# DeepFM on one core: biases, high parts, tile boundaries, first tile and tail put in other places

## The chip, the cores and the metric

The kernel runs on one core of a Trainium2 chip. The metric is the device time of one execution in microseconds (us). Three timed executions of the kernel before gave 153.31, 154.13 and 154.99 us; the median, 154.13 us, is the number to compare with.

## The reference

A DeepFM model on a batch of 512 samples with 13 numeric fields and 26 categorical fields (12500 entries each, 64 numbers per entry and one linear weight):

```python
lin = bias + x_num @ w_num + lin_cat[fid, x_cat].sum(axis=1)
vn = x_num[:, :, None] * v_num[None, :, :]
vc = v_cat[fid, x_cat]
v = jnp.concatenate([vn, vc], axis=1)
sum_v = v.sum(axis=1)
interactions = 0.5 * (sum_v * sum_v - (v * v).sum(axis=1)).sum(axis=1, keepdims=True)
deep_in = jnp.concatenate([x_num, vc.reshape(vc.shape[0], -1)], axis=1)
h = relu(deep_in @ W1 + b1); h = relu(h @ W2 + b2); h = relu(h @ W3 + b3)   # 1024, 512, 256 wide
return lin + interactions + (h @ Wo + bo)
```

## The kernel before

The batch is cut into 4 tiles t of 128 samples, the 1664 embedding columns into 13 chunks c of 128 (two fields each). "(t,c)" below is chunk c of tile t. Every product is made of three matmuls of float32r parts: a number is split into a high part (a copy with fewer bits) and a low part (the number minus its high part), and high·high, high·low and low·high are added up.

GpSimd (POOL) fetches the rows: two indirect DMAs per chunk, 104 in all, in the order of tiles and chunks (L225). One buffer `g` holds the 13 chunks of one tile; the DMA for (t,c) waits until (t-1,c) has been turned, squared and summed (L217 to L222).

TensorE (PE) runs an order written by hand. For each chunk, `step(t, c)` does two matmuls of 512 columns with `x_hi` and `w_hi` (`layer1_a`, L583), turns the next chunk's rows into `xt_ps` by a transpose (`turn_rows`, L574; this waits for the rows), then two with `w_lo` and two with `x_lo` (`layer1_b`, L590 and L593). `layer1_last` (L604 to L608) does a tile's last chunk, one half of the 1024 outputs at a time. Layers 2 and 3 of tile t-1 stand between the steps of tile t: `turn_hidden1` (L642), `layer2` in two halves (L650 to L659), `turn_hidden2` (L668), `layer3` (L677 to L691). The biases b2 and b3 come in as a matmul with a selector `pick` (L650, L691). `result_row` (L703, L705) turns one tile's sums into a row. During tile 0 and four steps of tile 1, `twin(i)` (L566) copies the high part of weight block i into PSUM by two matmuls with an identity, so that VectorE can subtract it from the raw block: `low_part` (L371). `numeric_terms` (L626, L628) makes the numeric fields' share of all four tiles at one place in tile 0.

ScalarE (ACT) makes the high parts of the weights (`high_part`, L234), of each turned chunk (`x_high`, L241), of the hidden layers (L271, L280) and of the numeric inputs (L256), the squares (L251) and relu of one half of layer 1 (L267) and of layer 2 (L276). VectorE (DVE) makes the low parts (L371, L376, L398, L416), the field sums (L404), relu of the other half (L412), the interaction terms (L428 to L441), the last dot product (L445) and the row numbers (L358 to L365). At its start it clears `hidden` (L453), and then makes the row numbers of tile 0, for which the first gather waits.

SyncE (SP) issues all other transfers. The raw weights go through a ring of 4 buffers; block i is fetched when both low parts of block i-4 exist (L183). Four copies of the numeric inputs (L192) and the constants (L194) go out early, between the fetches of blocks 2 and 3 and behind block 3.

A step is this:

```python
layer1_a(t, c)          # 2 matmuls, needs x_hi of (t,c)
turn_rows(t, c + 1)     # transpose, needs the rows of (t,c+1)
layer1_b(t, c)          # 4 matmuls, the last two need x_lo of (t,c)
```

Of the kernel before, what the change touches and what calls it, by code (L numbers as in the profile page):

```python
# [1 line left out]

# [7 lines left out]
I32 = mybir.dt.int32  # L10
ALU = mybir.AluOpType
# [5 lines left out]
ROW = K + 1  # L17
BATCH = 512
# [16 lines left out]

W1_ITEMS, W2_ITEMS, W3_ITEMS = CHUNKS, (H1 // P) * H2 // H1, (H2 // P) * H3 // H1
ITEMS = W1_ITEMS + W2_ITEMS + W3_ITEMS
RING = 4
SLOTS = 4
# [6 lines left out]
def deepfm_kernel(nc, x_cat, table, numeric, row_consts, weights, out):  # L46
    with ExitStack() as ctx:
# [10 lines left out]
        wrap = sb("wrap", [P, TILES * FIELDS])  # L58
# [6 lines left out]
        raw = sb("raw", [P, RING, H1])  # L65
        w_hi = sb("w_hi", [P, ITEMS, H1], F32R)
        w_lo = sb("w_lo", [P, ITEMS, H1], F32R)
        num_r = sb("num_r", [P, NCOLS], F32R)
# [10 lines left out]
        junk_fm = sb("junk_fm", [P, K], BF16)  # L79
# [11 lines left out]
        deep = sb("deep", [P, TILES])  # L91

# [6 lines left out]
        out_row = raw[0:1, 0, 0:BATCH]  # L99
# [6 lines left out]
        twin_ps = [ht_ps[0], ht_ps[1], acc2]  # L106

# [3 lines left out]
        raw_in = [sem(f"raw_in{s}") for s in range(RING)]  # L111
# [9 lines left out]
        twin_made = sem("twin_made")  # L121
        lo_made = sem("lo_made")
# [6 lines left out]
        xhi_done = sem("xhi_done")  # L129
# [19 lines left out]
        acc3_free = sem("acc3_free")  # L149
        deep_done = sem("deep_done")  # L150
        row_turned = sem("row_turned")
# [4 lines left out]

        def xt(n):
            return xt_ps[n % 2][:, 0:P]

        def xt_rows(n):  # L160

            return xt_ps[n % 2][0:1, P:2 * P]

        def embeddings(j):
            c0, c1 = chunks_of(j)
            return g[:, c0:c1, 1:1 + 2 * K]

        def linear(j):
            c0, c1 = chunks_of(j)
            return g[:, c0:c1, 0:2 * ROW:2 * ROW - 1]  # L170
# [4 lines left out]
        @block.sync  # L175
        def _(sp):
            by_tile = x_cat.rearrange("(t p) f -> p t f", p=P)

            def weight(i):
                if i >= RING:  # L180

                    sp.wait_ge(lo_made, 2 * (i - RING + 1))
                sp.dma_start(raw[:, i % RING, :], weights[i]).then_inc(raw_in[i % RING], 16)  # L183

            sp.dma_start(cat[:, 0, :], x_cat[0:P, :]).then_inc(cat_in[0], 16)
            weight(0)
            weight(1)
            sp.dma_start(cat[:, 1:TILES, :], by_tile[:, 1:TILES, :]).then_inc(cat_in[1], 16)
            weight(2)
            sp.wait_ge(num_zeroed, 1)  # L190
            for k in range(P // STACK):
                sp.dma_start(hidden[k * STACK:k * STACK + NROWS, :], numeric).then_inc(num_in, 16)  # L192
            weight(3)
            sp.dma_start(consts[:, :], row_consts).then_inc(consts_in, 16)  # L194
            for i in range(RING, ITEMS):
                weight(i)

            flat = out.rearrange("b o -> o b")
            sp.wait_ge(result_done, LAST)
            sp.dma_start(flat[:, 0:LAST * P], out_row[:, 0:LAST * P]).then_inc(stored, 16)  # L200
            sp.wait_ge(result_done, TILES)
            sp.dma_start(flat[:, LAST * P:BATCH], out_row[:, LAST * P:BATCH]).then_inc(stored, 16)
            sp.wait_ge(stored, 32)
# [27 lines left out]
        def _(act):  # L231
            def high_part(i):
                act.wait_ge(raw_in[i % RING], 16 * (i // RING + 1))
                act.activation(w_hi[:, i, :], raw[:, i % RING, :], ACT.Copy).then_inc(hi_made, 1)  # L234

            def x_high(t, c):
# [4 lines left out]
                act.activation(x_hi[:, n % SLOTS, :], xt(n), ACT.Copy).then_inc(xhi_done, 1)  # L241

            def squares(t, j):
# [7 lines left out]
                act.activation(junk_sq[:, 0:(c1 - c0) * P], embeddings(j), ACT.Square,  # L251
                               accum_out=sq_sum[:, t % 2, j:j + 1]).then_inc(squared, 1)

            def numeric_high():
                act.wait_ge(num_in, 64)
                act.activation(num_r[:, :], hidden[:, :], ACT.Copy).then_inc(num_hi_made, 1)  # L256
# [3 lines left out]
            def numeric_squares():  # L260

                act.wait_ge(num_lo_made, 3)
# [11 lines left out]
            def hidden2_relu(t):  # L274
                act.wait_ge(l2_done, t + 1)
                act.activation(h2, acc2[:, :], ACT.Relu).then_inc(relu2, 1)  # L276

            def hidden2_high(t):
                act.wait_ge(h2t_done, t + 1)
                act.activation(h2t_hi[:, :, :], ht_ps[0][:, :], ACT.Copy).then_inc(h2hi_done, 1)  # L280
# [5 lines left out]
            for c in range(CHUNKS):  # L286
                x_high(0, c)
                if c + 2 <= W1_ITEMS + 1:
                    high_part(c + 2)
                if c % 2 or c == CHUNKS - 1:  # L290
                    squares(0, c // 2)
                if c == 4:
                    numeric_high()
                if c == 7:
# [3 lines left out]
            x_high(1, 0)  # L298
            high_part(15)
# [17 lines left out]
            for c in range(8, CHUNKS):
# [563 lines left out]
```

## Time and profile before

| | us |
|---|---|
| median of the three timed executions | 154.13 |
| the profiled execution, its own time | 156.15 |
| its span, first to last instruction | 154.3 |
| PE busy | 136.5 |
| POOL busy (104 gathers and a few set-up instructions) | 99.9 |
| DVE busy | 77.8 |
| ACT busy | 57.9 |

The profiled execution took 156.15 us; 1.85 us of it lie outside the span. Times in the views are counted from the span's start. PE's busy time includes overlaps between matmuls, so what one matmul costs in a dense stretch is read from the distance between starts. The mean granted clock of TensorE was 0.989 of full speed.

### The profile page before, as it was taken

The page shows a single profiled execution, that of the slowest core. Times are in us where ns is not written, and L with a number is a line of the kernel's source. Part 1 is how long each engine was busy: PE and PEld are TensorE (multiplying, and loading weights), DVE is VectorE, ACT ScalarE, POOL GpSimd, SP SyncE. Part 2 cuts the span into 40 slices and gives each one's busy share as a digit, 9 for nine tenths or more (in the row PEclk, how much of TensorE's full clock was granted, in tenths as well). Part 3 has the DMA queues.
Part 4 walks back from the last instruction along what each step waited for, and adds up shares of the span by engine and source line. Part 5 has one row for each costly group of instructions (what it writes and reads, how often), then busy time and mean ns, then how long its engine had stood idle before and what let it go on. Part 6 is the DMA issues. An engine that isn't in the chain of part 4 may idle for free.

```text
span 154.3 us, 2072 instructions
## 1 busy us (share of the span) xinstructions
PE 136.5 (88%) x661; PEld 106.5 (69%) x661; DVE 77.8 (50%) x216; ACT 57.9 (38%) x153; POOL 99.9 (65%) x111
## 2 busy tenths in 40 slices
PE   0302999879999999999999999999999999999994
PEld 0102777547786776779777788877777788776992
DVE  4050487997579789213345334343456233343712
ACT  4501568576347642132235114222431322234120
POOL 3777777777777777777777777777777777500000
PEclk9999999999599999999999999999999999999999
DMA  4999686977768633333243343421433333300000
GB/s 113 345 133 303 110 216 192 304 246 195 194 165 226 211 27 29 25 26 30 27 28 27 31 26 26 28 27 26 28 30 26 28 30 26 26 5 4 0 0 0
DMA packets 6750, 13.66 MB, mean 89 GB/s; under 512 B 2578, under 2 KB 2708, under 8 KB 6740
## 3 DMA queue, kind: packets, MB, share of 16 engines
q0 software_dynamic: 3328, 3.47, 25.0%
q1 hardware_dynamic: 3412, 10.07, 21.2%
q8 instruction: 5, 0.08, 0.2%
q14 instruction: 5, 0.04, 0.1%
HBM read 13.53 MB, written 0.00 MB: 88 GB/s over the span
## 4 chain that ended last, share of the span: by engine, by line
PE 70%; DVE 15%; DMA 9%; issue 3%; ACT 1%; POOL 1%; DVEq 0%
PE acc L593 12%; PE acc L590 12%; PE acc L583 12%; DMA g<-in_table,rows 6%; DVE w_lo L371 5%; PE acc L659 4%; PE xt_ps L574 3%; PE acc L655 3%; PE acc L656 3%; DMA raw<-in_weights 3%; PE ht_ps L566 2%; DVE hidden L412 2%; DVE field_sum L404 2%; PE acc L677 1%; DVE num_r L376 1%
## 5 line engine op out<-in xcount | busy, mean ns | idle before, releaser
L225 POOL DMA_INDIRECT g<-in_table,rows x104 | 99.1, 953 | 33.2 <-issue 28.0
L241 ACT ACTIVATE x_hi<-xt_ps 128x128 fp32r<-128x128 f32 x52 | 14.3, 275 | 70.6 <-PE xt_ps L574 70.5
L398 DVE TENSOR_TENSOR x_lo<-xt_ps,x_hi 128x128 fp32r<-128x128 f32 x52 | 15.0, 288 | 46.5 <-ACT x_hi L241 46.5
L590 PE MATMUL acc<-w_lo,x_hi 128*128 128x512 f32 x96 | 35.2, 448 | 0.0
L593 PE MATMUL acc<-w_hi,x_lo 128*128 128x512 f32 x96 | 31.3, 408 | 1.4 <-DVE x_lo L398 1.4
L583 PE MATMUL acc<-w_hi,x_hi 128*128 128x512 f32 x96 | 31.4, 409 | 0.6 <-DVE hidden L412 0.3
L593 PEld LDWEIGHTS acc<-w_hi,x_lo 128*128 128x128 f32 x96 | 18.4, 194 | 6.7 <-DVE x_lo L398 2.4
L583 PEld LDWEIGHTS acc<-w_hi,x_hi 128*128 128x128 f32 x96 | 18.0, 194 | 5.3 <-ACT x_hi L241 1.0
L234 ACT ACTIVATE w_hi<-raw 128x1024 fp32r<-128x1024 f32 x18 | 19.0, 1053 | 6.1 <-DMA raw<-in_weights 6.1
L574 PE MATMUL xt_ps<-ident,g 128*128 128x128 f32 x52 | 14.6, 281 | 7.2 <-DMA g<-in_table,rows 7.2
L590 PEld LDWEIGHTS acc<-w_lo,x_hi 128*128 128x128 f32 x96 | 14.9, 196 | 4.9 <-issue 1.1
L371 DVE TENSOR_TENSOR w_lo<-raw,ht_ps 128x512 fp32r<-128x512 f32 x24 | 15.8, 679 | 4.3 <-PE ht_ps L566 4.3
L404 DVE TENSOR_REDUCE field_sum<-g 128x64 f32<-128x256 f32 (+1 forms) x28 | 15.8, 565 | 0.0
L566 PE MATMUL ht_ps<-w_hi,ident_r 128*128 128x512 f32 x24 | 9.8, 452 | 6.0 <-ACT w_hi L234 6.0
L574 PEld LDWEIGHTS xt_ps<-ident,g 128*128 128x128 f32 x52 | 7.6, 145 | 10.3 <-DMA g<-in_table,rows 7.9
L251 ACT ACTIVATE junk_sq<-g 128x256 bf16<-128x256 f32 (+1 forms) x28 | 11.0, 393 | 0.1
L566 PEld LDWEIGHTS ht_ps<-w_hi,ident_r 128*128 128x128 f32 x24 | 4.9, 211 | 7.1 <-issue 5.9
L655 PE MATMUL acc<-w_hi,h1t_hi 128*128 128x512 f32 x24 | 9.6, 401 | 0.0
L371 DVE TENSOR_TENSOR w_lo<-raw,acc 128x512 fp32r<-128x512 f32 x12 | 8.2, 681 | 2.8 <-PE acc L566 2.8
L656 PE MATMUL acc<-w_lo,h1t_hi 128*128 128x512 f32 x24 | 9.5, 396 | 0.0
L659 PE MATMUL acc<-w_hi,h1t_lo 128*128 128x512 f32 x24 | 6.7, 400 | 0.1
L416 DVE TENSOR_TENSOR h1t_lo<-ht_ps,h1t_hi 128x512 fp32r<-128x512 f32 x8 | 5.4, 690 | 1.7 <-ACT h1t_hi L271 1.4
(99 smaller groups left out, 154.9 us busy)
## 6 DMA issues: line engine op xcount, KB each, us to landing
raw<-in_weights SPq DMA_DIRECT2D x18, 512.0 KB, 4.5
g<-in_table,rows POOLq DMA_INDIRECT x104, 3.4
hidden<-in_numeric SPq DMA_DIRECT2D x4, 108.1 KB, 7.2
consts<-in_row_consts SPq DMA_DIRECT2D x1, 129.0 KB, 10.8
cat<-in_x_cat SPq DMA_DIRECT2D x1, 39.0 KB, 7.0
cat<-in_x_cat SPq DMA_DIRECT2D x1, 13.0 KB, 1.7
out<-raw SPq DMA_DIRECT2D x1, 1.5 KB
out<-raw SPq DMA_DIRECT2D x1, 0.5 KB
```

Of the source, the lines that this page charges most:

```text
L225: pool.indirect_dma_start(g[:, c, a * ROW:(a + 1) * ROW], None, table, bass.IndirectOffsetOnAxis(rows[:, t, 2 * c + a:2 * c + a + 1], 0))\
L234: act.activation(w_hi[:, i, :], raw[:, i % RING, :], ACT.Copy).then_inc(hi_made, 1)
L241: act.activation(x_hi[:, n % SLOTS, :], xt(n), ACT.Copy).then_inc(xhi_done, 1)
L371: dve.tensor_tensor(w_lo[:, i, cols], raw[:, i % RING, cols], twin_ps[d % 3][:, :], ALU.subtract).then_inc(lo_made, 1)
L398: dve.tensor_tensor(x_lo[:, n % SLOTS, :], xt(n), x_hi[:, n % SLOTS, :].bitcast(F32), ALU.subtract).then_inc(xlo_done, 1)
L404: dve.tensor_reduce(field_sum[:, t % 2, j, 0:K], embeddings(j).rearrange("p c (a k) -> p k c a", a=2), AX.XY, ALU.add).then_inc(summed, 1)
L566: pe.matmul(twin_ps[d % 3][:, :], ident_r[:, :], w_hi[:, i, a * HALF:(a + 1) * HALF], start=True, stop=True).then_inc(twin_made, 1)
L574: pe.transpose(xt(n), g[:, c, 1:1 + P], ident[:, :]).then_inc(xt_done, 1)
L583: pe.matmul(acc[:, :], x_hi[:, n % SLOTS, :], w_hi[:, c, w], start=(c == 0), stop=False)
L590: pe.matmul(acc[:, :], x_hi[:, n % SLOTS, :], w_lo[:, c, w], start=False, stop=False)
L593: mm = pe.matmul(acc[:, :], x_lo[:, n % SLOTS, :], w_hi[:, c, w], start=False, stop=False)
L655: pe.matmul(acc2[:, :], h1t_hi[:, c, :], w_hi[:, i, w], start=False, stop=False)
```

## The change

The gathers on GpSimd stay as they are, 104 in the same order with the same waits. What is changed:

- **First transfers.** SP issues the row numbers' input, blocks 0 to 2, the rest of the row numbers' input, block 3. Blocks 4 to 17 are issued by ACT, each behind an `x_high`; the numeric inputs (three copies in place of four) and constants by ACT at chunks 4 to 6 of tile 0. DVE clears `hidden` behind the first row numbers. At chunks 3 and 5 the transpose goes behind `layer1_b` of the chunk before (`SLOW_ROWS`).
- **Numeric work** is split by columns over chunks 7 to 10 of tile 0; `numeric_terms` goes tile by tile, one at the end of tile 0 and one in each of the first three steps of tile 1.
- **Twins.** For blocks 14 to 17 ACT writes the second half's twin into PSUM; PE makes the first half's alone.
- **Biases.** For tiles 0 to 2, b2 and b3 are added by DVE (`hidden2_bias`, `deep_sum`); relu of layer 2 moves into the split of the turned layer 2.
- **High parts** of the turned chunks from (1,4) on are made by DVE (`tensor_copy` in `x_low`), but for each tile's first and the last tile's last two. The ring of `x_hi` has 3 slots in place of 4.
- **Tile boundaries.** `first_step` sets one half's matmuls between the two halves' transposes of the hidden layer; layer 2 comes behind it.
- **Results** of tiles 0 to 2 are turned together in the last tile.
- **Tail.** The last chunk's transpose comes behind all of chunk 11; the bias matmuls of layer 2 come right behind it; relu, transposes and splits of the last hidden layer go by quarters; the bias of layer 3 comes inside layer 3.

```diff
+SHARED = W1_ITEMS + 1
+SLOTS = 3
+SLOW_ROWS = [3, 5]
+ACT_HIGH = [(n // CHUNKS, n % CHUNKS) for n in range(CHUNKS + 4)]
+ACT_HIGH += [(t, 0) for t in range(2, TILES)] + [(LAST, CHUNKS - 2), (LAST, CHUNKS - 1)]
+DVE_HIGH = [(t, c) for t in range(TILES) for c in range(CHUNKS) if (t, c) not in ACT_HIGH]
...
         def _(act):
+            def weight(i):
+                act.wait_ge(lo_made, 2 * (i - RING + 1))
+                act.dma_start(raw[:, i % RING, :], weights[i]).then_inc(raw_in[i % RING], 16)
...
             def high_part(i):
                 act.wait_ge(raw_in[i % RING], 16 * (i // RING + 1))
                 act.activation(w_hi[:, i, :], raw[:, i % RING, :], ACT.Copy).then_inc(hi_made, 1)
+                if i >= SHARED:
+                    act.wait_ge(lo_made, 2 * i - 2)
+                    act.activation(act_twins[i % 2][:, :].bitcast(F32R), raw[:, i % RING, HALF:H1], ACT.Copy)\
+                       .then_inc(act_twin_made, 1)
...
             for c in range(CHUNKS):
                 x_high(0, c)
+                weight(c + RING)
                 if c + 2 <= W1_ITEMS + 1:
                     high_part(c + 2)
+                if c == 4:
+                    act.wait_ge(num_zeroed, 1)
+                    numeric_stacks(0, 1)
+                if c == 5:
+                    numeric_stacks(1, 3)
+                if c == 6:
+                    act.dma_start(consts[:, :], row_consts).then_inc(consts_in, 16)
...
+            act.wait_ge(l1_half0, TILES)
+            for q in range(2):
+                act.activation(h1[:, quarter(q)], acc1[0][:, quarter(q)], ACT.Relu).then_inc(relu1a, 1)
+            for q in range(4):
+                act.wait_ge(h1t_done, 2 * LAST + q + 1)
+                act.activation(h1t_hi[:, 2 * q:2 * q + 2, :], quarter_ps[q][:, 0:QUARTER], ACT.Copy)\
+                   .then_inc(h1hi_done, 1)
...
             def x_low(t, c):
                 n = t * CHUNKS + c
-                dve.wait_ge(xhi_done, n + 1)
+                if (t, c) in DVE_HIGH:
+                    dve.wait_ge(l1_done, n - SLOTS + 1)
+                    dve.wait_ge(xt_done, n + 1)
+                    dve.tensor_copy(x_hi[:, n % SLOTS, :], xt(n)).then_inc(xhi_dve, 1)
+                x_high_made(dve, t, c)
...
+            def hidden2_bias(t):
+                dve.wait_ge(l2_done, t + 1)
+                dve.wait_ge(biases_in, 16)
+                dve.tensor_tensor(h2, acc2[:, :], biases[:, 0:H2], ALU.add).then_inc(relu2, 1)
...
             def deep_sum(t):
                 dve.wait_ge(l3_done, t + 1)
-                dve.scalar_tensor_tensor(junk_h3[:, :], acc3[:, 0:H3], 0.0, consts[:, 0:H3],
+                h3 = acc3[:, 0:H3]
+                if t < LAST:
+                    dve.tensor_tensor(biased3, h3, biases[:, H2:H2 + H3], ALU.add).then_inc(bias3_added, 1)
+                    dve.wait_ge(bias3_added, t + 1)
+                    h3 = biased3
+                dve.scalar_tensor_tensor(junk_h3[:, :], h3, 0.0, consts[:, 0:H3],
...
+            def first_step(t, turn=None):
+                n = t * CHUNKS
+                x_high_made(pe, t, 0)
+                for a, relu in enumerate((relu1a, relu1b)):
+                    acc, w = halves[a]
+                    pe.wait_ge(relu, t)
+                    pe.matmul(acc[:, :], x_hi[:, n % SLOTS, :], w_hi[:, 0, w], start=True, stop=False)
+                    pe.matmul(acc[:, :], x_hi[:, n % SLOTS, :], w_lo[:, 0, w], start=False, stop=False)
+                    if a == 0:
+                        turn_rows(t, 1)
+                        if turn:
+                            turn()
+                pe.wait_ge(xlo_done, n + 1)
+                for acc, w in halves:
+                    mm = pe.matmul(acc[:, :], x_lo[:, n % SLOTS, :], w_hi[:, 0, w], start=False, stop=False)
+                mm.then_inc(l1_done, 1)
```

Three places of the new order. PE at the boundary from tile 1 to tile 2, before:

```order
L604 MATMUL acc_1<-w_hi,x_hi 128x512
L605 MATMUL acc_1<-w_lo,x_hi 128x512
L608 MATMUL acc_1<-w_hi,x_lo 128x512
L574 MATMUL xt_ps<-ident,g 128x128
L642 MATMUL ht_ps<-ident,hidden 128x128 x8
L650 MATMUL acc<-num_r 128x512
L655 MATMUL acc<-w_hi,h1t_hi 128x512
```

and now:

```order
L746 MATMUL acc_1<-w_hi,x_lo 128x512
L696 MATMUL xt_ps<-ident,g 128x128
L775 MATMUL ht_ps<-ident,hidden 128x128 x4
L706 MATMUL acc_0<-w_hi,x_hi 128x512
L707 MATMUL acc_0<-w_lo,x_hi 128x512
L696 MATMUL xt_ps<-ident,g 128x128
L775 MATMUL ht_ps<-ident,hidden 128x128 x4
L706 MATMUL acc_1<-w_hi,x_hi 128x512
L707 MATMUL acc_1<-w_lo,x_hi 128x512
L714 MATMUL acc_0<-w_hi,x_lo 128x512
L714 MATMUL acc_1<-w_hi,x_lo 128x512
L786 MATMUL acc<-w_hi,h1t_hi 128x512
```

The eight transposes of the hidden layer are parted, the new tile's first six matmuls stand around the second four and ahead of layer 2, and the bias matmul L650 is gone. PE at the last chunk of the last tile, before:

```order
L583 MATMUL acc_0<-w_hi,x_hi 128x512
L583 MATMUL acc_1<-w_hi,x_hi 128x512
L574 MATMUL xt_ps<-ident,g 128x128
L590 MATMUL acc_0<-w_lo,x_hi 128x512
L590 MATMUL acc_1<-w_lo,x_hi 128x512
L593 MATMUL acc_0<-w_hi,x_lo 128x512
L593 MATMUL acc_1<-w_hi,x_lo 128x512
L604 MATMUL acc_0<-w_hi,x_hi 128x512
```

and now:

```order
L731 MATMUL acc_0<-w_hi,x_lo 128x512
L731 MATMUL acc_1<-w_hi,x_lo 128x512
L696 MATMUL xt_ps<-ident,g 128x128
L929 MATMUL acc<-num_r 128x256
L929 MATMUL xt_ps<-num_r 128x256
L742 MATMUL acc_0<-w_hi,x_hi 128x512
L743 MATMUL acc_0<-w_lo,x_hi 128x512
```

The last transpose stands behind chunk 11's last matmul, and only the two short bias matmuls (L929) stand between it and the chunk's own matmuls. ACT in tile 0, chunks 4 and 5, before:

```order
L241 ACTIVATE x_hi<-xt_ps 128x128
L234 ACTIVATE w_hi<-raw 128x1024
L256 ACTIVATE num_r<-hidden 128x1730
L257 ACTIVATE junk_h,v_sq<-hidden 32x64
L241 ACTIVATE x_hi<-xt_ps 128x128
L234 ACTIVATE w_hi<-raw 128x1024
L251 ACTIVATE junk_sq,sq_sum<-g 128x256
```

and now:

```order
L283 ACTIVATE x_hi<-xt_ps 128x128
L260 DMA raw<-in_weights 128x1024
L271 ACTIVATE w_hi<-raw 128x1024
L266 DMA hidden<-in_numeric 16x1730
L283 ACTIVATE x_hi<-xt_ps 128x128
L260 DMA raw<-in_weights 128x1024
L271 ACTIVATE w_hi<-raw 128x1024
L266 DMA hidden<-in_numeric 16x1602
L266 DMA hidden<-in_numeric 16x1730
L293 ACTIVATE junk_sq,sq_sum<-g 128x256
```

ACT now issues the weight fetch between `x_high` and `high_part`, and waits there for the low parts that free the buffer; the numeric transfers are new here, and the wide numeric copy (L256) has left.

## Rows read from the trace of the kernel before

**Rows 1.** Page, part 2: the span in 40 slices; one digit is tenths
```profile
POOL 3777777777777777777777777777777777500000
```

**Rows 2.** Timeline, POOL: first and last gather (start, length, what, idle before)
```profile
3.43 1.10 POOL L225 DMA_INDIRECT g<-in_table,rows  x1 [1.77 <-DVE rows L365]
...
132.95 0.94 POOL L225 DMA_INDIRECT g<-in_table,rows  x1 [0.30 <-issue]
```

**Rows 3.** Tile g: time to landing of gathers issued at 131.7 and 132.95
```profile
DMA to landing us min/median/max: 2.4/2.9/3.3
```

**Rows 4.** Timeline, PE: rows turned for (0,0), (1,0) and (3,12)
```profile
14.34 0.47 PE L574 MATMUL xt_ps<-ident,g 128*128 128x128 f32 x1 [7.18 <-DMA g<-in_table,rows]
...
48.93 0.27 PE L574 MATMUL xt_ps<-ident,g 128*128 128x128 f32 x1
...
139.05 0.27 PE L574 MATMUL xt_ps<-ident,g 128*128 128x128 f32 x1
```

**Rows 5.** Chain that ended last, in order of time: start, length, what
```profile
4.83 9.46 DMA g<-in_table,rows
...
76.56 0.46 PE acc L583 x2
...
145.22 0.47 PE acc L798 x4
```

**Rows 6.** Timeline, PE: numeric terms of two tiles; one result row
```profile
36.99 0.38 PE L628 MATMUL acc<-v_sq,hidden 32*128 32x1 f32 x2
...
37.53 0.38 PE L628 MATMUL acc<-v_sq,hidden 32*128 32x1 f32 x2
...
78.37 0.27 PE L574 MATMUL xt_ps<-ident,g 128*128 128x128 f32 x1
...
79.10 0.74 PE L590 MATMUL acc<-w_lo,x_hi 128*128 128x512 f32 x2
```

**Rows 7.** Timeline: boundary from tile 2 to tile 3
```profile
111.51 0.27 PE L574 MATMUL xt_ps<-ident,g 128*128 128x128 f32 x1
...
111.67 0.42 PEld L642 LDWEIGHTS ht_ps<-ident,hidden 128*128 128x128 f32 x4 [0.24 <-ACT hidden L267]
...
111.88 0.28 ACT L241 ACTIVATE x_hi<-xt_ps 128x128 fp32r<-128x128 f32 x1 [0.27 <-PE xt_ps L574]
...
112.46 0.42 PEld L642 LDWEIGHTS ht_ps<-ident,hidden 128*128 128x128 f32 x4 [0.37 <-DVE hidden L412]
```

**Rows 8.** Timeline: tail
```profile
140.10 0.39 PE L604 MATMUL acc<-w_hi,x_hi 128*128 128x512 f32 x1
...
146.94 0.63 PE L798 MATMUL acc<-w_hi,h1t_lo 128*128 128x256 f32 x4
...
147.60 0.39 ACT L344 ACTIVATE hidden<-acc 128x256 f32<-128x256 f32 x1 [3.87 <-PE acc L798]
```

**Rows 9.** Timeline: DVE beside POOL, at the start, at 29 and at 44
```profile
1.17 1.50 DVE L453 MEMSET hidden<- 128x1730 f32 x1 [1.17 <-PEq L874]
...
1.37 0.29 POOL L211 TENSOR_SCALAR_AFFINE_SELECT ident<-ident 128x128 f32<-128x128 f32 x1 [0.16 <-POOL ident L209]
...
29.42 1.29 DVE L376 TENSOR_TENSOR num_r<-hidden,num_r 64x1090 fp32r<-64x1090 f32 x1
...
29.81 1.72 POOL L225 DMA_INDIRECT g<-in_table,rows  x1 [0.30 <-issue]
...
44.31 0.94 POOL L225 DMA_INDIRECT g<-in_table,rows  x1 [0.30 <-PE xt_ps L574]
...
44.63 0.43 DVE L382 COPY num_terms<-acc 128x268 f32<-128x268 f32 x1
```

**Rows 10.** Page, part 6, and tile raw for the issue at 5.03: landing
```profile
raw<-in_weights SPq DMA_DIRECT2D x18, 512.0 KB, 4.5
...
DMA to landing us min/median/max: 10.9/10.9/10.9
```

**Rows 11.** Windows: PE busy (x), PEld, DVE, ACT, POOL, granted clock, DMA, GB/s
```profile
39.00:42.00 3.00, 3.00 (x9) 2.28 (x10) 2.13 (x5) 1.04 (x2) 2.09 (x4) 0.55 0.71 220
```

More of the change, by code:

```diff
@@ L231, in _, with numeric_stacks @@
         def _(act):
+            def weight(i):
+                act.wait_ge(lo_made, 2 * (i - RING + 1))
+                act.dma_start(raw[:, i % RING, :], weights[i]).then_inc(raw_in[i % RING], 16)
+            def numeric_stacks(k0, k1):
+                for k in range(k0, k1):
+                    n = NSEL0 if k == 1 else NCOLS
+                    act.dma_start(hidden[k * STACK:k * STACK + NROWS, 0:n], numeric[:, 0:n])\
+                      .then_inc(num_in, 16)
             def high_part(i):
@@ L339, in _ @@
[L339 to L341 removed]
+            squares(1, 4)
+            squares(1, 5)
+            squares(1, 6)
+            hidden1_relu(1)
+            x_high(2, 0)
+            hidden1_high(1, 0)
+            hidden1_high(1, 1)
+            squares(2, 0)
+            hidden2_high(1)
+            squares(2, 1)
+            squares(2, 2)
+            squares(2, 3)
+            squares(2, 4)
+            squares(2, 5)
+            squares(2, 6)
@@ new lines, in turn_hidden1 @@
+            def turn_hidden1(t, a):
+                pe.wait_ge((relu1a, relu1b)[a], t + 1)
+                if t == 0:
+                    pe.wait_ge(lo_made, 2 * ITEMS)
+                elif a == 0:
+                    pe.wait_ge(h2lo_done, t)
+                else:
+                    pe.wait_ge(h1lo_done, 2 * t)
+                for c in range(4):
+                    mm = pe.transpose(ht_ps[a][:, c * P:(c + 1) * P],
+                                      h1[:, a * HALF + c * P:a * HALF + (c + 1) * P], ident[:, :])
+                mm.then_inc(h1t_done, 1)
@@ L672, in _, with layer3_high @@
             i3 = W1_ITEMS + W2_ITEMS
-            def layer3_high(chunks):
+            def layer3_high(chunks, first=False):
                 for c in chunks:
                     w = slice(c * H3, (c + 1) * H3)
-                    pe.matmul(acc3[:, 0:H3], h2t_hi[:, c, :], w_hi[:, i3, w], start=False, stop=False)
+                    pe.matmul(acc3[:, 0:H3], h2t_hi[:, c, :], w_hi[:, i3, w], start=(first and c == 0),
+                              stop=False)
                     pe.matmul(acc3[:, 0:H3], h2t_hi[:, c, :], w_lo[:, i3, w], start=False, stop=False)
@@ L829, in _ @@
             layer3_low(range(0, 2), False)
+            pe.matmul(acc3[:, 0:H3], pick, num_r[:, H2:H2 + H3], start=False, stop=False)
             pe.wait_ge(h2hi_done, TILES + 1)
```

449 lines of the change are left out of this document (248 added, 201 removed).

## The prediction

> **What bounds the kernel now.** First the page's part 2. POOL stands at 7 tenths in nearly every slice and stops around slice 35 [rows 1]: it is a stream without a gap. The timeline of POOL shows it: first gather at 3.43, last at 132.95 [rows 2]. That is 103 steps in 129.5 us, 1.257 us each, and 0.30 of each is the gap ahead of an issue [rows 2]. The last gather lands 3.3 us after its issue, the longer of the two figures of that window [rows 3], so at 136.25.
>
> Then PE. Its transposes show where a tile stands: (0,0) at 14.34, (1,0) at 48.93, (3,12) at 139.05 [rows 4]. The last of them starts 2.8 us after its rows landed (139.05 - 136.25). So at the end PE is late, not the gather, but only by 2.8 us. At the start it is the other way: PE sat idle 7.18 us for the rows of (0,0) [rows 4], which landed 9.46 us after the second gather's issue at 4.83 [rows 5].
>
> So there are two chains of nearly one length, the instructions of PE and the stream of POOL, and the reader should hold on to the 2.8 us between them. The change shortens PE's chain in many places and leaves the gathers alone. Whatever PE gains ahead of (3,12), only 2.8 us of it can count. What it gains behind (3,12) counts in full.
>
> **PE between the transposes of (1,0) and (3,12).** The stretch is 139.05 - 48.93 = 90.1 us [rows 4]. In dense work two matmuls of 512 columns take 0.46 to 0.47 us, so 0.235 each, and four of 256 columns 0.47, so 0.117 each [rows 5].
> - Four twins leave PE (blocks 14 to 17): 4 x 0.235 = 0.94 less.
> - Three bias matmuls of 512 columns and three of 256: 3 x 0.235 + 3 x 0.117 = 1.06 less.
> - A result row pushes the next L590 from some 0.03 behind the transpose's start at 78.37 to 79.10 [rows 6]: 0.70. Three go, one with a single operand comes, at half of it: 2.1 - 0.35 = 1.75 less.
> - The numeric terms of three tiles come in. One tile's take 37.53 - 36.99 = 0.54 [rows 6]: 1.62 more.
> - A boundary holds 0.24 us of waiting for ACT's relu and 0.37 for DVE's [rows 7]. With six other matmuls around the second transposes both should go: 2 x 0.61 = 1.22 less, for two boundaries.
>
> In sum 90.1 - 3.35 = 86.75 us. If nothing at all were gained in tile 0, PE would reach (3,12) at 48.93 + 86.75 = 135.7, already before the rows at 136.25. So the first tile's new order, the split numeric work and the removed throttled stretch (granted clock 0.55 in 39 to 42 [rows 11]) are worth nothing to the end. They are cover: PE may start (1,0) as late as 49.5 (136.25 - 86.75) without moving the end.
>
> **The gather stream.** Its start hangs on the row numbers. DVE clears `hidden` at 1.17 to 2.67 [rows 9] and then makes them; the clear now goes behind. I take the gain as 0.1; it lies between 0 and the clear's 1.50. In the new place the clear runs beside the first gather. POOL made its identity at 1.37 to 1.66 inside the clear, in 0.29 us [rows 9], so I give that no cost; if it held the first gather, at most 1.50.
>
> One gather took 1.72 instead of 0.94 us, 0.78 more: the one at 29.81, which began while DVE's subtraction of 29.42 ran [rows 9]. That subtraction reads two SBUF operands. The change has three such subtractions of at most 546 columns (about 0.7 each, worked out from 1.29 for 1090 [rows 9]), and three dot products that now read SBUF twice. I keep 0.78 for all of them; the ends are 0 and some 3 x 0.7 = 2.1.
>
> The Trainium skill has a rule for this: "SBUF — State Buffer", section "Who interferes with whom", says that a DVE instruction with two SBUF inputs contends with a GpSimd instruction that reads SBUF, and whichever starts second waits. The gather at 29.81 agrees. By the rule alone, all six new instructions could hold one gather each, and the sum would be up to two microseconds longer.
>
> 34 casts of the turned chunks move from ACT to DVE. The nearest row is a copy from PSUM to SBUF of 268 columns, 0.43 us at 44.63, while a gather ran at its usual 0.94 [rows 9]. So I take a cast at no cost to POOL. For PE, a cast of 0.28 (ACT's time for the shape [rows 7]) has to fit between a transpose and the next step's matmuls. Four matmuls (0.94) stand there, so it is hidden. If DVE were in the middle of another job, it could cost PE a few tenths at a step, against a cover that grows with what tile 0 gains.
>
> So the last rows land at 136.25 - 0.1 = 136.15, and the transpose of (3,12) starts at about 136.2, not 139.05: **2.85 us less**, the first term.
>
> **Behind the last transpose.** Before, it starts at 139.05 and the chunk's own first matmul at 140.10 [rows 4, 8]: 1.05, filled by chunk 11's four matmuls. Now chunk 11 is done, and the way goes by ACT's copy. ACT starts 0.37 behind a transpose (111.51 to 111.88) and takes 0.28 [rows 7]; with 0.05 to PE (as from the landing at 14.29 to PE's start at 14.34 [rows 4, 5]) that is 0.70. The two bias matmuls (0.235) lie inside it. **0.35 less.**
>
> From there to the end of the first half of layer 2 it is 140.10 to 147.41 (146.94 and four times 0.117 [rows 5, 8]): 7.31 us. PE's work in it is 6 x 0.235 + 8 transposes of 0.11 (0.42 for four [rows 7]) + 2 x 0.117 + 36 x 0.117 = 6.74. The bias matmuls have left it (0.235), and the waits shrink: relu of 256 columns takes 0.39 [rows 8], so the first quarter is ready when the sixth matmul ends, and only the third quarter (DVE, behind the second half) leaves PE waiting, about 0.2; the first split leaves none. My count by the new order gives 6.7. **0.6 less.** What follows, down to the output, hangs on ACT and DVE by turns and is the same instructions; the moved bias of layer 3 falls into a wait. Nothing.
>
> **Sum.** Span 154.3 - 2.85 - 0.35 - 0.6 = 150.5; with the 1.85 us around it, 152.35 for an execution like the profiled one (156.15). That one lies 2.02 above the median of the timed runs, 154.13. If the difference carries over whole, the median becomes 150.3. If the profiled run was slow on PE's chain alone and POOL's pace is the same in all, it stays near 152.3. I take 150.7, near the first, since both chains were recorded in one way.
>
> **The rivals.**
> 1. *Before is nearer to the gathers than its trace says.* The timed runs may lack the throttled stretch [rows 11]; at 0.55 of full clock those 3 us lose about 1.4. Then PE's lead over the rows is spent before the change, and it gains little more than the tail's 0.95 and some 1.4: about 152.2. For it: the timed runs are all shorter than the profiled one. Against it: their spread, 153.3 to 155.0, is itself as large. 0.12.
> 2. *The clock falls near the end.* Once PE runs ahead, it waits about 1 us in each of the last steps (2.5 us of POOL per chunk against 1.5 of PE). The trace has a fall to 1.2 GHz, behind a stretch with small numeric matmuls [rows 6, 11]. Another such stretch of some 3 us across the tail would cost half of it, 1.5: 152.2. Against it: the mean granted clock of 0.989 leaves room for hardly more than that one fall (3 us at 0.55 take 0.9% of the span), though PE waits for some tenths at every boundary [rows 7]. 0.08.
> 3. *Slower: the weight ring on ACT.* ACT issues block c+4 only behind `x_high` of (0,c), and waits in its own queue until the block lands. From one `x_high` to the transpose four chunks on it is the landing L plus 2.7 (0.65 for the copy, 1.05 for the high part, two twins and two matmuls). With the median L of 4.5 [rows 10] a chunk takes 1.8 us, below the gathers' 2.5. The numeric copies and constants now go out in the middle of it. With the 10.9 us that block 3 took in the crowded start [rows 10], a chunk takes 3.4. With the first rows at 10 to 14.3, (0,12) is turned at 51 to 55 and (1,0) some 3.8 later, at 55 to 59. That passes 49.5 by 5 to 9 us, and the median would be 156 to 160. It decides once (1,0) comes later than 49.5, and the kernel is slower than before from about 53.3. Against it: L was 10.9 only when some 2 MB were queued. 0.08.
> 4. *The casts hold the gathers.* If each of the 34 held a gather for 0.28, the last rows would come up to 9.5 later. The copy at 44.63 speaks against it. 0.02, in the slower part too.
>
> The forecast itself has 0.70. That the change does not do what it says is no rival: the new order shows every move.
>
> **How the numbers follow.** A measurement of this kernel can tell about 1% from no change, so faster means under 152.6, slower over 155.7. The forecast's own spread (gather start 0 to 1.5 earlier, held gathers 0 to 2.1, what the median carries over) is 149.2 to 152.5; nearly all of it is faster. Of rivals 1 and 2, at 152.2, a quarter counts as faster, since their times lie near the bound, and the rest as same, so I give faster 0.74, same 0.16, slower 0.10 (rivals 3 and 4). The range, 149.2 to 153.0, takes in the first two rivals and leaves out the slow ones.
>
> **What would show it.** In the profile of the changed kernel: POOL's first gather at 3.2 to 3.4 and the last between 132 and 133.5 (right), or the last over 134 (gathers held). PE's transpose of (3,12) within 0.2 of the landing of the last rows, with a wait marked by the gather. (0,0) turned at about 10 and (1,0) at 43 to 45, hence earlier by 4 or more without any effect on the end. From (3,12) to the output 14.3 us in place of 15.25. The prediction is wrong if (3,12) is turned well after its rows have landed, or if the granted clock is at half in the last 20 us.

## The result, and the profile after

The kernel after takes 153.07 us, the median of 24 executions (152.45 to 153.56). The kernel before, run beside it, took 154.87 us (24 executions, 153.31 to 157.19). The gain is 1.8 us, 1.2% by the medians. Without the executions that ran over 1.5% longer than the fastest of their kernel, a slower state, the ratio is 0.991, with an interval of 0.989 to 0.993: a small gain, clear of the noise, near the 1% that the prediction takes as the least that can be told from no change. The prediction was 150.7, with a range up to 153.0; the result lies 0.07 above the range.

The profiled execution of after took 152.44 us, with a span of 150.6. The prediction's sum for an execution like the profiled one was 152.35, with a span of 150.5. So the step from profile to profile came out, but in part by luck: (3,12) comes 3.2 us sooner where 2.85 were predicted, the tail gives 0.5 where 0.95 were, and the two misses cancel. The step from the profile to the median was sized wrongly. The page, parts 1, 2 and 4, of after:

```profile
span 150.6 us, 2053 instructions
...
PE 133.5 (89%) x641; PEld 102.4 (68%) x641; DVE 88.9 (59%) x255; ACT 52.2 (35%) x128; POOL 99.3 (66%) x111
...
POOL 2777777777777777777777777777777777730000
PEclk9999999999999999999999999999999999999999
...
PE 44%; POOL 30%; issue 11%; DMA 9%; DVE 4%; POOLq 1%; ACT 0%; DVEq 0%; ACTq 0%
```

POOL's slices look as in [rows 1]. New is its place in the chain that ended last: 30% of the span, by far the most of it gathers (POOL g L250 30%). In before the same line of the page reads:

```profile
PE 70%; DVE 15%; DMA 9%; issue 3%; ACT 1%; POOL 1%; DVEq 0%
```

The clock row of after has no dip. DVE's busy time rose from 77.8 to 88.9 us and ACT's fell from 57.9 to 52.2. The timeline of POOL, first and last gather, beside [rows 2]:

```profile
3.55 1.10 POOL L250 DMA_INDIRECT g<-in_table,rows  x1 [1.88 <-DVE rows L426]
...
132.39 0.94 POOL L250 DMA_INDIRECT g<-in_table,rows  x1 [0.30 <-issue]
```

The last gather lands 3.3 us after its issue, as in [rows 3], at 135.7. The timeline of PE, turned rows of (0,0), (1,0), (2,12), (3,9) to (3,12), then the first of the last chunk's matmuls and the last four of layer 2's first half, beside [rows 4, 8]:

```profile
9.84 0.48 PE L696 MATMUL xt_ps<-ident,g 128*128 128x128 f32 x1 [2.42 <-DMA g<-in_table,rows]
...
43.86 0.27 PE L696 MATMUL xt_ps<-ident,g 128*128 128x128 f32 x1
...
103.39 0.30 PE L696 MATMUL xt_ps<-ident,g 128*128 128x128 f32 x1 [0.79 <-DMA g<-in_table,rows]
...
128.63 0.30 PE L696 MATMUL xt_ps<-ident,g 128*128 128x128 f32 x1
...
130.85 0.30 PE L696 MATMUL xt_ps<-ident,g 128*128 128x128 f32 x1 [0.52 <-DMA g<-in_table,rows]
...
133.27 0.30 PE L696 MATMUL xt_ps<-ident,g 128*128 128x128 f32 x1 [0.71 <-DMA g<-in_table,rows]
...
135.85 0.30 PE L696 MATMUL xt_ps<-ident,g 128*128 128x128 f32 x1
...
136.58 0.50 PE L742 MATMUL acc<-w_hi,x_hi 128*128 128x512 f32 x1 [0.19 <-ACT x_hi L283]
...
143.12 0.64 PE L945 MATMUL acc<-w_hi,h1t_lo 128*128 128x256 f32 x4
```

In before PE waited for rows once, at the very start. Here it waits for them in tile 0 (1.79 us at (0,6), 1.07 at (0,8), 0.30 at (0,12)), catches up with the gathers again at the end of tile 2 and in the last three chunks, and turns (3,12) 0.15 us after its rows land. From there to the end it is 150.6 - 135.85 = 14.75 us, where before had 15.25.

### The profile page after: what moved, and what is told of

It reads as the page before. It is cut to its first block, busy times and chain, and to the rows that moved or that the text cites. A ratio compares the mean times of both kernels' runs of the same rounds, so it can differ in the third digit from the quotient of the medians.

```text
span 150.6 us, 2053 instructions
## 1 busy us (share of the span) xinstructions
PE 133.5 (89%) x641; PEld 102.4 (68%) x641; DVE 88.9 (59%) x255; ACT 52.2 (35%) x128; POOL 99.3 (66%) x111
## 4 chain that ended last, share of the span: by engine, by line
PE 44%; POOL 30%; issue 11%; DMA 9%; DVE 4%; POOLq 1%; ACT 0%; DVEq 0%; ACTq 0%
POOL g L250 30%; DMA g<-in_table,rows 8%; PE acc L721 5%; PE acc L728 5%; PE acc L731 5%; PE acc L790 2%; PE acc L786 2%; PE acc L787 2%; PE xt_ps L696 2%; PE acc L742 2%; PE acc L808 1%; PE acc L746 1%; PE acc L743 1%; DMA cat<-in_x_cat 1%; DVE field_sum L478 1%
## 5 line engine op out<-in xcount | busy, mean ns | idle before, releaser
L250 POOL DMA_INDIRECT g<-in_table,rows x104 | 98.4, 946 | 33.3 <-issue 28.3
L728 PE MATMUL acc<-w_lo,x_hi 128*128 128x512 f32 x90 | 32.3, 440 | 0.0
L721 PE MATMUL acc<-w_hi,x_hi 128*128 128x512 f32 x90 | 29.7, 411 | 0.2 <-DVE x_hi L470 0.2
L731 PE MATMUL acc<-w_hi,x_lo 128*128 128x512 f32 x90 | 28.8, 402 | 0.0
L731 PEld LDWEIGHTS acc<-w_hi,x_lo 128*128 128x128 f32 x90 | 17.1, 191 | 4.4 <-DVE x_lo L472 0.4
L721 PEld LDWEIGHTS acc<-w_hi,x_hi 128*128 128x128 f32 x90 | 16.5, 194 | 4.7 <-ACT x_hi L283 1.3
L470 DVE CAST x_hi<-xt_ps 128x128 fp32r<-128x128 f32 x31 | 9.0, 289 | 16.5 <-PE xt_ps L696 16.3
L688 PE MATMUL ht_ps<-w_hi,ident_r 128*128 128x512 f32 x19 | 7.8, 454 | 6.2 <-ACT w_hi L271 6.2
L283 ACT ACTIVATE x_hi<-xt_ps 128x128 fp32r<-128x128 f32 x21 | 5.6, 269 | 16.3 <-PE xt_ps L696 16.1
L319 ACT ACTIVATE h2t_hi<-ht_ps 128x512 fp32r<-128x512 f32 x3 | 1.8, 597 | 24.0 <-PE ht_ps L799 24.0
L688 PEld LDWEIGHTS ht_ps<-w_hi,ident_r 128*128 128x128 f32 x19 | 3.9, 217 | 6.8 <-issue 6.2
```

The costliest lines, as they stand in the source:

```text
L250: pool.indirect_dma_start(g[:, c, a * ROW:(a + 1) * ROW], None, table, bass.IndirectOffsetOnAxis(rows[:, t, 2 * c + a:2 * c + a + 1], 0))\
L688: pe.matmul(twin_ps[d % 3][:, :], ident_r[:, :], w_hi[:, i, a * HALF:(a + 1) * HALF], start=True, stop=True).then_inc(twin_made, 1)
L721: pe.matmul(acc[:, :], x_hi[:, n % SLOTS, :], w_hi[:, c, w], start=(c == 0), stop=False)
L728: pe.matmul(acc[:, :], x_hi[:, n % SLOTS, :], w_lo[:, c, w], start=False, stop=False)
L731: mm = pe.matmul(acc[:, :], x_lo[:, n % SLOTS, :], w_hi[:, c, w], start=False, stop=False)
```

## The experiments

Theory G: in after the stream of gathers sets the end, and before is ordinarily only 1 to 1.5 us later than that stream, not 2.8. Theory P: before's profile is typical. All runs of one group shared a chip and their runs of the kernel before.

**Two more gathers.** Between tiles 0 and 1, into a spare tile, in after (e1) and before (e2):

```diff
+                for k in range(2 if t == 1 else 0):
+                    pool.indirect_dma_start(
+                        spare[:, k, :], None, table,
+                        bass.IndirectOffsetOnAxis(rows[:, 1, k:k + 1], 0)).then_inc(spare_in, 16)
```

e1_after_gather2. 

> The changed kernel with two more gathers between tile 0 and tile 1, whose rows nobody reads. Theory G (the gather stream sets when the last rows are turned): the whole stream behind them comes 2 x 1.25 = 2.5 us later, and so does the end: about 155.6 (153.1 + 2.5). Rival P (PE's own chain of instructions sets the end): no change, 153.1.

e2_before_gather2. 

> The kernel before with the same two gathers. In its profiled execution (156.15 us) PE turned the last rows 2.8 us after they had landed; if that lead holds in every execution, 2.5 us more of gathers are hidden: no change, 154.9. If a typical execution (154.87, 1.3 us shorter) has only some 1.5 us of lead, the end comes about 1 us later: 155.9.

Measured: after 155.12 us (154.69 to 155.70), 2.05 more than without; before 155.99 us (155.31 to 156.53), 0.83 more than the 155.16 beside it. After pays most of the 2 x 1.25, before a third (ratio 1.006, 1.002 to 1.011). So PE of before is ordinarily 1.2 us (2.05 - 0.83) to 1.7 us (2.5 - 0.83) later than its rows, and not 2.8. In the trace of e2, with the clock full, PE waits for the last rows and turns (3,12) 3.45 us after the last issue (POOL and PE):

```profile
135.90 0.94 POOL L232 DMA_INDIRECT g<-in_table,rows  x1 [0.30 <-issue]
...
139.35 0.30 PE L581 MATMUL xt_ps<-ident,g 128*128 128x128 f32 x1 [0.80 <-DMA g<-in_table,rows]
```

Two gathers are enough to take the bound from PE in before. G holds.

**Less work on PE.** The matmuls `x_hi` by `w_lo` of chunks 5 to 10 of tile 2 are left out, 12 x 0.235 = 2.8 us:

```diff
-                for acc, w in halves:
-                    pe.matmul(acc[:, :], x_hi[:, n % SLOTS, :], w_lo[:, c, w], start=False, stop=False)
+                if t != 2 or c not in range(5, 11):
+                    for acc, w in halves:
+                        pe.matmul(acc[:, :], x_hi[:, n % SLOTS, :], w_lo[:, c, w], start=False, stop=False)
```

e3_after_less_pe. 

> The changed kernel without the high-by-low products (w_lo) of layer 1 in chunks 5 to 10 of tile 2: 12 matmuls of 512 columns, 12 x 0.235 = 2.8 us less for PE. Theory G: PE waits longer for rows instead, no change, 153.1. Rival P: 150.3.

e4_before_less_pe. 

> The kernel before without the same 12 matmuls. If PE's lead over the rows is 2.8 us in every execution: 2.8 less, 152.1. If the gather stream stands as a floor 1.5 us below the typical execution (last rows at 136.25, plus 15.25 from their transpose to the end, plus 1.85 around the span: 153.35): 153.4.

Measured: after 152.68 us (0.39 less), before 153.67 us (1.5 less than the 155.16 beside it; ratio 0.992, 0.988 to 0.996). The edit took less from PE than its matmuls: from (2,5) to (2,12) PE needs 107.16 - 97.05 = 10.11 us in the trace of e4 and 109.06 - 97.32 = 11.74 in before, 1.63 less and not 2.8. A step without the two matmuls waits for ACT's copy of the turned rows, as here in e4:

```profile
99.72 0.30 PEld L583 LDWEIGHTS acc<-w_hi,x_hi 128*128 128x128 f32 x2 [0.39 <-ACT x_hi L241]
```

So before keeps 1.5 of 1.63 us (1.2 between the executions with the clock full, 154.81 and 153.62). That sets a lower bound on its ordinary lateness, and does not tell 1.5 us from P's 2.8. After keeps 0.39, a quarter, as G has it.

**The kernel before once more.**

e5_before_again. 

> The kernel before, unchanged, seen once more with a trace. G (the gathers end both kernels, and the kernel before is ordinarily late to them by 1 to 1.5 us only): the transpose of (3,12) 4.4 to 5.0 us behind the issue of the last gather, and a span of 152.5 to 153.5, if no stretch of half clock stands in tile 0; with such a stretch 1.2 us more. P (the profiled execution was typical): 6.1 us behind that issue and a span near 154.3 with the clock full.

Measured: 155.93 us, span 154.1, (3,12) turned at 138.77, 5.9 behind the last issue. The windows of tile 0's end (columns as in [rows 11]):

```profile
36.00:39.00 3.00, 3.00 (x18) 2.53 (x17) 1.38 (x3) 1.52 (x4) 2.16 (x3) 1.00 0.79 200
39.00:42.00 3.00, 3.00 (x9) 2.31 (x8) 2.16 (x5) 1.23 (x2) 2.31 (x3) 0.50 0.81 211
42.00:45.00 3.00, 3.00 (x14) 2.37 (x14) 1.72 (x5) 0.96 (x2) 2.39 (x3) 0.93 0.64 195
```

The stretch of half clock (1.2 GHz) of [rows 11] is there again, behind the small numeric matmuls, so this execution is G's second case; P's figures were for a full clock, and it does not decide between them. What the stretch is worth shows beside e7 (below), which has the clock full and turns (0,0) at 13.89, as e5 does at 13.92. Turned rows of (1,0) and (3,12) in e5, then of (1,0) in e7:

```profile
48.70 0.27 PE L574 MATMUL xt_ps<-ident,g 128*128 128x128 f32 x1
...
138.77 0.27 PE L574 MATMUL xt_ps<-ident,g 128*128 128x128 f32 x1
```

```profile
47.33 0.27 PE L574 MATMUL xt_ps<-ident,g 128*128 128x128 f32 x1
```

(1,0) comes 1.4 us sooner with the clock full; from there to (3,12) it is 90.1 us in e5 as in [rows 4]. In the list of all executions of before that ran beside the experiments, 49 with a mean granted clock of 0.995 or more have a median of 154.85 us, 26 with less have 155.89. That is 1.0 us. The clock is not all of the spread: the 49 alone lie between 153.48 and 156.12. Why is not shown; the first rows alone are turned between 13.24 and 14.34 in the traces of before, e2, e4, e5 and e7. Of after, 16 with the clock full have 152.95 and 10 with less 153.27: there all but 0.3 of the loss is covered. The profiled execution of before, at 0.989, was like the 26.

**Without the gathers' bound.** Eight gathers are left out, in after (e6) and before (e7):

```diff
-                    for a in range(2):
+                    for a in range(0 if t in (1, 2) and c in (6, 7) else 2):
```

e6_after_less8. 

> The kernel after without 8 gathers (chunks 6 and 7 of tiles 1 and 2 keep the rows of tile 0): the gathers' share of these chunks is left out. The last rows come 8 x 1.25 = 10 us sooner, so that PE alone ends the kernel. G: from the spacing of the transposes in dense stretches of the trace after, PE would turn (3,12) at about 132.3 in place of 135.85, 3.5 us sooner: 149.5 us. P (PE ends the kernel after already, the gathers only just keep up): not below 152.5 us. If the gathers alone counted, 143.1 us.

e7_before_less8. 

> The kernel before without the same 8 gathers, left out in the same way. PE ends it here with and without them. G: the slow executions gain nothing and the quick ones, which sat on the gathers, a few tenths: 154.4 to 155.1 us; the difference to the kernel after without them is then 5 us, PE's whole gain, of which 1.8 can be seen with all gathers. If the gathers ended the kernel before too, some 2 us or more less than it.

Measured: after 149.63 us (149.14 to 149.96), before 155.11 us beside 154.87 (ratio 1.002, 0.998 to 1.006). The difference, 5.5 us, is what the change takes off PE's chain and the tail. All gathers in place, 1.8 of it is to be seen. (3,12) is turned at 133.45 in e6 and at 138.22 in e7, and 3.3 of these 4.8 us are gained ahead of (1,0), turned at 44.05 and at 47.33. In e6 PE turns the last rows, (3,11) and (3,12), without a wait, 7.4 us behind their landing (last issue 122.77):

```profile
131.01 0.27 PE L696 MATMUL xt_ps<-ident,g 128*128 128x128 f32 x1
...
133.45 0.27 PE L696 MATMUL xt_ps<-ident,g 128*128 128x128 f32 x1
```

**The tail alone undone.** PE's part, with halves in place of quarters on ACT and DVE:

```diff
-                    layer1_a(t, CHUNKS - 2)
-                    layer1_b(t, CHUNKS - 2)
-                    turn_rows(t, CHUNKS - 1)
...
+                    step(t, CHUNKS - 2)
...
-            turn_quarter(0)
...
+            turn_hidden1(LAST, 0)
+            turn_hidden1(LAST, 1)
```

e8_after_old_tail. 

> The kernel after with the tail of before: the last transpose ahead of chunk 11's last four matmuls, relu, transposes and splits of the last hidden layer by halves, bias matmuls of layer 2 behind them. By the prediction's terms 0.35 + 0.6 = 0.95 us more than the kernel after, 154.0 us. By the two profiles (15.25 against 14.75 us from the transpose of (3,12) to the end) 0.5 more, 153.6 us. If the tail's gain was nothing, 153.1 us.

Measured: 153.48 us (152.86 to 154.00, 12 executions), 0.41 more (0.23 between the executions with the clock full, 153.18 and 152.95): near the profiles' 0.5, and not 0.95.

**The start.** The old first transfers in after (e9), a new start in before (e10), and that start with the new tail (e11). Of e10:

```diff
             weight(0)
             weight(1)
+            weight(2)
             sp.dma_start(cat[:, 1:TILES, :], by_tile[:, 1:TILES, :]).then_inc(cat_in[1], 16)
-            weight(2)
-            sp.wait_ge(num_zeroed, 1)
-            for k in range(P // STACK):
-                sp.dma_start(hidden[k * STACK:k * STACK + NROWS, :], numeric).then_inc(num_in, 16)
             weight(3)
...
+                if i == RING + 1:
+                    sp.wait_ge(num_zeroed, 1)
+                    for k in range(P // STACK):
+                        sp.dma_start(hidden[k * STACK:k * STACK + NROWS, :], numeric).then_inc(num_in, 16)
...
-            dve.memset(hidden[:, :], 0.0).then_inc(num_zeroed, 1)
             dve.wait_ge(cat_in[0], 16)
             row_numbers(slice(0, FIELDS), 0)
...
+            dve.memset(hidden[:, :], 0.0).then_inc(num_zeroed, 1)
```

e9_after_old_start. 

> The kernel after with the first transfers of before: SP issues all weights, the numeric inputs and the constants in the old order (three numeric copies), and DVE clears hidden first; all else as after. The prediction's claim that tile 0's gain is only cover, PE being free to start (1,0) as late as 49.5: no change, 153.1 us. R (read from the kernel after without 8 gathers, where PE turned (3,12) at 133.45, 2.4 us ahead of the time with all gathers): (0,0) at 13.9 and (1,0) at 47.5 to 48, 3.5 to 4 us later than after, so that PE is 1.1 to 1.6 us late to the last rows: 154.2 to 154.7 us.

e10_before_new_start. 

> The kernel before with its first transfers in a new order and nothing else: blocks 0 to 2, the other row numbers, block 3, numeric inputs behind block 5, constants behind block 8, hidden cleared behind the first row numbers; SP still issues all. The prediction's claim (tile 0 is worth nothing at the end) with a kernel before that is late by 2.8 us: at most a small change. R: the first rows turned at about 10 in place of 14, (1,0) at 43.5 to 45, so that PE meets the last rows: 153.3 to 153.6 us, nearly the whole gain of the change without any of its savings on PE. If the old order costs nothing: 154.9 us.

e11_before_start_tail. 

> The kernel before with that start and with the tail of the kernel after (last transpose behind chunk 11, quarters), and nothing else: no twins, biases, result rows, boundaries or high parts moved. R: these two parts alone give the time of the kernel after, 153.0 us (152.8 to 153.3). If PE's other savings count: 153.6 us or more.

Measured: e9 152.80 us (4 executions, 152.76 to 153.10), e10 154.57 us (153.74 to 158.12), before beside them 155.12. e11 falls in two: three executions with the clock full took 153.94 to 154.05 us, nine with less 155.54 to 158.48 (median of all 157.05). My reading R, that the time of tile 0 decides how late PE is at the end, was wrong in all three. Start and tail alone do not give the time of after: with the clock full e11 is 1.0 us below before beside it (155.0) and 1.1 above after (152.95). In e9 (0,0) is turned at 13.09, 3.25 later than after, but (1,0) at 44.58, only 0.7 later. After had spent its early start on waits for rows: 3.2 us in tile 0, where e9 waits 0.46, at (0,12). Both end tile 0 at the gathers' pace, and the gathers of e9 are themselves 0.7 later (last issue 133.07 in place of 132.39). In e10 (0,0) came at 10.00 as expected, and then this happened (timeline of PE, then windows):

```profile
10.00 0.48 PE L577 MATMUL xt_ps<-ident,g 128*128 128x128 f32 x1 [2.35 <-DMA g<-in_table,rows]
...
20.10 0.30 PE L577 MATMUL xt_ps<-ident,g 128*128 128x128 f32 x1 [3.26 <-DMA g<-in_table,rows]
...
47.33 0.27 PE L577 MATMUL xt_ps<-ident,g 128*128 128x128 f32 x1
```

```profile
13.00:18.00 5.00, 3.84 (x16) 2.73 (x14) 3.75 (x11) 2.28 (x5) 3.78 (x5) 1.00 0.97 189
18.00:23.00 5.00, 2.90 (x8) 2.34 (x9) 1.02 (x3) 1.62 (x4) 3.78 (x5) 0.74 1.00 216
23.00:28.00 5.00, 5.00 (x22) 3.68 (x21) 3.71 (x10) 4.02 (x8) 3.78 (x5) 0.91 0.90 217
```

The four numeric copies now went out together (tile hidden), and the gathers issued from 11.2 to 13.7 (tile g) were long in landing:

```profile
L196 SPq DMA_DIRECT2D hidden<-in_numeric x4: 420/420/430, 12.7 to 14.1; - x4
```

```profile
L227 POOL DMA_INDIRECT g<-in_table,rows x3: 944/944/947, 11.2 to 13.7; - x3
...
DMA to landing us min/median/max: 4.4/7.5/8.0
```

The landing line counts from issue. Gathers that after issued between 13 and 18 took 4.5 to 5.1 us, and at the kernel's end it is near 3 [rows 3]. PE waited 3.26 us for (0,3), and the granted clock, 1.00 before, was 0.74 in the window in which the wait ended. In the profiled execution of e11 (span 156.3) the wait was 5.91 us, and the clock stood at 0.75 in 18 to 23 and 0.56 in 23 to 28. So the moved transfers only move the crowd: in both traces the gathers beside the four copies are late. That the copies hold them back, and not the weight blocks in flight with them, was not tried apart. After sends one copy at chunk 4 and two at chunk 5; its gathers of 23 to 28 took 5.1 to 6.5 us. Whether that or the split of the numeric work makes its tile 0 shorter was not tried apart.

**How late may PE start tile 1?** Twelve repetitions of a product at the end of tile 0 (its share is then counted thirteen times):

```diff
+                    for k in range(12):
+                        for acc, w in halves:
+                            pe.matmul(acc[:, :], x_hi[:, c % SLOTS, :], w_lo[:, c, w], start=False, stop=False)
```

e12_after_late_tile1. 

> The kernel after with 24 matmuls of 512 columns more at the end of tile 0 (chunk 11's product with w_lo added twelve more times), 24 x 0.235 = 5.6 us on PE, so that (1,0) is turned at 49.5 in place of 43.9: exactly as late as the prediction allowed. The prediction's cover: no change, 153.1 us. R (cover of 2.4 us, from the kernel after without 8 gathers, where PE turned (3,12) at 133.45 against 135.85): 5.6 - 2.4 = 3.2 us more, 156.3 us, and (3,12) turned at about 139.1.

Measured: two executions with the clock full took 154.40 and 154.52 us, two with 0.989 and 0.978 took 157.36 and 158.12. Turned rows of (1,0) and (3,12) in the profiled one, span 152.6:

```profile
49.33 0.27 PE L696 MATMUL xt_ps<-ident,g 128*128 128x128 f32 x1
...
137.93 0.27 PE L696 MATMUL xt_ps<-ident,g 128*128 128x128 f32 x1
```

The stretch without any wait is 137.93 - 49.33 = 88.6 us. Against rows at 135.6 here (last issue 132.15 and 3.45), PE may start (1,0) at 47.0 and no later. Both bounds on record were off: the prediction's cover reached to 49.5, and R's to 46.3 (43.9 + 2.4).

## Why the prediction was wrong, point by point

**The step that failed** is the last of the sum: "I take 150.7, near the first, since both chains were recorded in one way". The 2.8 us between PE and the rows belong to executions like the profiled one. It held a stretch of half clock for which the mean clock of 49 of the 75 executions of before leaves no room, and which costs 1.0 us by the medians and 1.4 in the rows of e5 and e7. With the clock full, before takes 154.85 us, a span of 153.0, and with its tail of 15.25 PE turns (3,12) at 137.75: 1.5 us late. By e7's (1,0) and the 90.1 us behind it, it would be 137.4 and 1.2 late, and e1 and e2 give 1.2 to 1.7. Both chains were recorded in one execution, but it is PE's chain alone that the clock lengthens. POOL's pace is the same: the last gather goes at 132.90 in e5, and in e7, with the clock full and eight steps of 1.257 fewer, at 122.82, which is 132.9 with them. So a gain measured against the rows' landing does not carry over. Rival 1 said just this, and I put 0.12 on it. Its own terms give 154.13 - 0.95 - 1.4 = 151.8, and not the 152.2 that it states. Of the 1.3 us from there to 153.07, 0.45 is the tail, counted at 0.95, and 0.74 is the start from 154.13, the median of three executions; that of 24 was 154.87. The forecast's miss of 2.4 us holds the same 0.74, which is the luck of three executions; the other 1.6 is a gain put too high, by this step and by the tail. Neither of the two signs by which the prediction would have called itself wrong came: (3,12) follows its rows, and the clock is full at the end. They ask what bounds after, and the mistake was how far before lay from that bound.

**The first term**, 2.85 less, came out as 3.2 in its execution: (3,12) at 135.85 in place of 139.05, since the last gather goes 0.56 sooner (132.39 and 132.95) and not 0.1. Worked back from the medians it is 1.4: 152.95 us with the clock full is a span of 151.1, less 14.75 gives 136.35 in place of 137.75.

**The gather stream.** The start did not gain 0.1: DVE has the row numbers' input at 2.64 and the first gather goes at 3.55, 0.1 later. The held gather's 0.78 went, where I kept it, but that is the luck of this execution: with the same order two gathers were held in e6, by 0.27 and 0.37 us. The new dot products held none here, and two in e8, by 0.07 and 0.13 us. The clear of `hidden` beside the first gather (1.10 us as before) and the casts on DVE cost POOL nothing (mean of a gather 946 ns), so rival 4 is out.

**PE from (1,0) to (3,12)** was to be 86.75 us and is 88.6 (e12). Of the missing 1.85, 0.94 is a term that I left out: the last transpose now stands behind chunk 11's last four matmuls, inside this stretch. The rest is mostly the boundaries. From the old tile's last matmul to layer 2's first, in e7 (the order of before) and in e6 (the order of after):

```profile
110.45 0.39 PE L608 MATMUL acc<-w_hi,x_lo 128*128 128x512 f32 x1
...
112.35 0.40 PE L655 MATMUL acc<-w_hi,h1t_hi 128*128 128x512 f32 x1
```

```profile
105.51 0.39 PE L746 MATMUL acc<-w_hi,x_lo 128*128 128x512 f32 x1
...
108.48 0.39 PE L786 MATMUL acc<-w_hi,h1t_hi 128*128 128x512 f32 x1
```

In e7 the way is 1.90, of which 0.235 is the bias and stands in a term of its own. In e6 it is 2.97, less the six matmuls and the transpose that have moved in (1.41 and 0.11), so 1.45. That is 0.2 us gained per boundary and not 0.61. The waits of [rows 7] stand in the row of weight loads, and PE's pipe was probably still busy in part of them; no run tried that. About 0.1 us goes to the parting of the transposes: the first matmul of 512 columns behind a group of them takes 0.33 us to the next in place of 0.235 (106.44 to 106.77 in e6), and the new order has one such place more. A result row cost 0.72 where I took 0.70 (from (3,8) to (3,9) before takes 2.23 us, a plain step 1.51), the one for three tiles 0.51 where I took 0.35 (2.02 in e12).

**The first tile** was to be cover, worth nothing. e9 agrees for the transfers. For the whole of tile 0 the cover is 47.0 - 43.86 = 3.1 us and not 5.6, and before's (1,0), at 47.33 in e7 with the clock full and at 48.93 in the profile, lies behind that limit by 0.3 to 1.9. So tile 0's new order counts, by that much.

**The tail.** From (3,12) to the last chunk's first matmul it is 0.73 (predicted 0.70, before 1.05). From there to the end of layer 2's first half it is 136.58 to 143.59, 7.01 (predicted 6.7, before 7.31): half the gain. Behind it 0.1 is given back. In sum 0.5 by the profiles and 0.41 by e8, in place of 0.95.

**The other rivals.** The weight ring on ACT did no harm: blocks landed in 4.9 us (median), and (1,0) came at 43.86. The clock did not fall near the end, though PE waits there.

Put together for executions with the clock full (a split of the measured gain, and no check of it): 154.85 less 1.4 (PE's lateness, now bounded by the rows) less 0.5 (tail) is 152.95. Of the 5.5 us that the change saves on PE, the gathers leave 1.8.

## What to carry to other kernels

When two chains end within a few microseconds of each other, a saving on one is worth only the distance between them, so take that distance from several executions or bound it: before's floor was its last landing, 136.25, and its tail of 15.25, with 1.85 around the span 153.35 us, and the fastest of its 24 executions took 153.31, of the 75 beside the experiments 153.48. No saving on PE ahead of (3,12) could go below that. To see what an edit did to a hidden chain, take the bound away, as the two kernels with eight gathers fewer do. And read from the trace what an edit took off a chain: e3 and e4 left out 2.8 us of matmuls, and PE's chain got 1.63 shorter.

## What the runs showed of the hardware

In these traces a gather that begins while a DVE subtraction of two SBUF operands is running ends 0.82 us behind it. DVE and POOL in e5 (timelines):

```profile
29.15 1.29 DVE L376 TENSOR_TENSOR num_r<-hidden,num_r 64x1090 fp32r<-64x1090 f32 x1
```

```profile
29.88 1.38 POOL L225 DMA_INDIRECT g<-in_table,rows  x1 [0.30 <-issue]
```

The subtraction ends at 30.44 and the gather 0.82 later, at 31.26. In before [rows 9] the subtraction ended at 30.71 and the gather at 31.53: again 0.82. In after, a gather that began at 37.41 beside a subtraction of 36.86 to 37.58 ended at 38.40, 0.82 behind it, and took 0.99 in place of 0.94:

```profile
36.86 0.72 DVE L446 TENSOR_TENSOR num_r<-hidden,num_r 32x546 fp32r<-32x546 f32 x1
```

```profile
37.41 0.99 POOL L250 DMA_INDIRECT g<-in_table,rows  x1 [0.30 <-issue]
```

The Trainium skill, "SBUF — State Buffer", section "Who interferes with whom", has the rule that a DVE instruction with two SBUF inputs and a GpSimd instruction that reads SBUF contend, and that the one that comes second waits. These rows agree for a gather that comes second, and add the price: what is left of the subtraction less 0.12 us (0.90 left cost 0.78, 0.56 cost 0.44, 0.17 cost 0.05). So it hangs on where the gather happens to begin: the one subtraction of 1.29 us held a gather by 1.06 in e2, and two of the shorter ones held two by 0.27 and 0.37 in e6. That the change as such made the hold smaller is not shown. For a subtraction that comes second no wait is to be seen: in after the one at 34.00 began inside the gather of 33.67 to 34.62 and took 0.72, as the next did.
